# A conv chain on Trainium2: attention's tap weights laid out by TensorE, weight loads and one shift copy moved, weight building spread out

## The edit

The tap weights of attention are no longer loaded in full (504 KB) but as a table of 9 rows with a selection matrix; seven small PE matmuls spread them over the partitions into PSUM, ACT copies them out, POOL multiplies them by the pointwise weights (DVE did), ACT rounds them in three pieces, and DVE's subtraction of the rounded part now stands ahead of the group norm's scales, where it stood behind the normalisation. The three writes of ones into `taps_c` go from DVE to ACT, one of ACT's copies for slab 0 goes to DVE. The second layer's three raw weight loads are issued by the SP queue when x has landed; POOL issued them before, the third one only during slab 2. The copy of `xm` that DVE made for every later slab is made by ACT (`shift_middle`). The transfers that move the centre of slab 1 are issued by ACT. The eight pieces of the weight building stood at blocks 11 to 20 and now stand at blocks 3 to 28.

```diff
...
         raw0_pw, raw0_taps = place("raw0_pw", 2, 3 * C), place("raw0_taps", ATT_PASSES, 3 * C)
+        tap_table = place("tap_table", 3 * C + ATT_PASSES * 128)
+        tap_values, tap_rows = tap_table[0:TAPS, 0:3 * C], tap_table[0:TAPS, 3 * C:].rearrange("p (a b) -> p a b", b=128)
         v_pix = place("v_pix", PAIRS, BLOCKS, 2 * C)
         v_chan = place("v_chan", PAIRS, SLAB)
...
-        PRODUCT_AT, COMBINE_AT = 11, 14
+        PRODUCTS_AT, COMBINES_AT = (3, 7, 15, 23), (11, 19, 25, 28)
...
-        RAW0_LOADS = [(raw0_pw[:, :, :], d["pw0"]), (raw0_taps[:, :, :], d["taps0"])]
+        TABLE_PIECES = [slice(0, 3), slice(3, 6), slice(6, ATT_PASSES)]
...
+            sp.wait_ge(x_in[PAIRS - 1], 16)
+            for load in (small_load(1), taps_load(1, slice(0, SPLIT)), taps_load(1, slice(SPLIT, TAPS))):
+                sp.dma_start(*load).then_inc(raw_loaded[1], 16)
...
                                 sp.wait_ge(slot_free, o - SLOTS + 1)
-                            move_centre(sp, phase, o)
+                            if o > 1:
+                                move_centre(sp, phase, o)
                         else:
                             sp.wait_ge(centre, 2)
                         k, e, h = o % SLOTS, (o // 2) % 2, HALF * (o % 2)
...
-            pool.wait_ge(x_in[PAIRS - 1], 16)
-            pool.wait_ge(raw0_loaded, 16 * len(RAW0_LOADS))
-            raw_load(1, small_load(1))
-            raw_load(1, taps_load(1, slice(0, SPLIT)))
-            pool.wait_ge(t_ready[2], moved(0, 2)[0])
-            raw_load(1, taps_load(1, slice(SPLIT, TAPS)))
-            pool.wait_ge(att_conv, 8)
+            pool.wait_ge(pw0_loaded, 16)
+            for n, at in enumerate(TABLE_PIECES):
+                pool.wait_ge(taps_copied, n + 1)
+                pw = raw0_pw[:, 0 if n < 2 else 1, :].unsqueeze(1).broadcast_to([128, at.stop - at.start, 3 * C])
+                pool.tensor_tensor(raw0_taps[:, at, :], raw0_taps[:, at, :], pw, ALU.mult).then_inc(w_product[0], 1)
+            pool.wait_ge(att_conv, 4)
             for dst, src in ATT_LOADS:
                 pool.dma_start(dst, src).then_inc(att_loaded, 16)
...
                 pe.wait_ge(spread_ready, call + 1)
                 pe.matmul(ps_var, groups[:, :], spread[:, :], start=True, stop=True).then_inc(group_var, 1)
+            pe.wait_ge(tap_table_loaded, 16)
+            for n, at in enumerate(TABLE_PIECES):
+                for p in range(at.start, at.stop):
+                    mm = pe.matmul(bank[n][:, 3 * C * (p - at.start):3 * C * (p - at.start + 1)], tap_rows[:, p, :], tap_values, start=True, stop=True)
+                mm.then_inc(taps_spread, 1)
             pe.wait_ge(first_loaded, 16 * len(FIRST_LOADS))
             norm(NORM0)
...
                 if o:
                     pe.wait_ge(staged, o + 1)
+                    pe.wait_ge(staged_act, o)
                 for k in range(BLOCKS):
...
         def _(act):
+            act.dma_start(tap_table[0:TAPS, :], d["taps0"]).then_inc(tap_table_loaded, 16)
+            act.dma_start(raw0_pw[:, :, :], d["pw0"]).then_inc(pw0_loaded, 16)
             for dst, src in FIRST_LOADS:
                 act.dma_start(dst, src).then_inc(first_loaded, 16)
-            act.wait_ge(x_in[1], 16)
-            for dst, src in RAW0_LOADS:
-                act.dma_start(dst, src).then_inc(raw0_loaded, 16)
...
                     if phase == 0:
                         wait(act, pool_cleared, 1 - part)
-                        act.copy(taps[HALF:HALF + WHOLE, 0, 1, lo:hi], xn[0:WHOLE, 0, lo:hi])
-                        ins = act.copy(taps[HALF + WHOLE:128, 0, 1, lo:hi, 0:W - 1], xn[0:WHOLE, 0, lo:hi, 1:W])
+                        ins = act.copy(taps[HALF:HALF + WHOLE, 0, 1, lo:hi], xn[0:WHOLE, 0, lo:hi])
...
             act.wait_ge(table_loaded, 1)
+            for n, at in enumerate(TABLE_PIECES):
+                act.wait_ge(taps_spread, n + 1)
+                act.copy(flat(raw0_taps[:, at, :]), bank[n][:, 0:3 * C * (at.stop - at.start)]).then_inc(taps_copied, 1)
+                act.wait_ge(first_loaded, 16 * len(FIRST_LOADS))
+                act.copy(taps_c[ONES:128, n], ones_row[ONES:128, :].unsqueeze(1).broadcast_to([128 - ONES, STAGED, W]))
+            for n, at in enumerate(TABLE_PIECES):
+                act.wait_ge(w_product[0], n + 1)
+                act.copy(w_att[:, at, 0, :], raw0_taps[:, at, :]).then_inc(w_rounded[0], 1)
             norm(NORM0)
-            act.wait_ge(w_product[0], 2)
-            act.copy(w_att[:, :, 0, :], raw0_taps[:, :, :]).then_inc(w_rounded[0], 1)
             first_copies(0)
             normalise_x(0, 1)
+            act.wait_ge(parts, 1)
+            move_centre(act, 0, 1)
+
+            def shift_middle(o):
+
+                k, e, h = o % SLOTS, (o // 2) % 2, HALF * (o % 2)
+                act.wait_ge(parts, o // 2 + 1)
+                if o < SLOTS:
+                    act.wait_ge(pool_cleared, SLOTS)
+                else:
+                    act.wait_ge(slot_free, o - SLOTS + 1)
+                act.copy(taps[HALF + WHOLE:128, k, 0, :, 0:W - 1], xm[h:h + WHOLE, e, :, 1:W]).then_inc(staged_act, 1)
+
+            shift_middle(1)
...
                     act.copy(fold_in[:, b % 2, :], ps_att[b % QKV_BANKS][:, 3 * C:6 * C]).then_inc(att_half, 1)
                     if k == 0 and o % 2 and o // 2 + 2 < PAIRS:
                         normalise_x(0, o // 2 + 2)
-                    if b - PRODUCT_AT - 1 in range(0, 2 * BUILD_PIECES, 2):
-                        round_weights(1, (b - PRODUCT_AT - 1) // 2)
+                    if k == 2 and o + 2 < SLABS:
+                        shift_middle(o + 2)
+                    if b - 1 in PRODUCTS_AT:
+                        round_weights(1, PRODUCTS_AT.index(b - 1))
...
                 for part, (lo, hi) in enumerate(PARTS_OF_FIRST):
-                    lo = max(lo, 1)
+                    first, lo = lo, max(lo, 1)
                     dve.tensor_scalar(xn[:, 0, lo:hi, :], x_rows[:, lo:hi, :], gscale[:, 0, 0:1], gshift[:, 0, 0:1], ALU.mult, ALU.add).then_inc(first_normal, 1)
-
-            def ones(slot):
-                then_wait(dve.tensor_copy(taps_c[ONES:128, slot], ones_row[ONES:128, :].unsqueeze(1).broadcast_to([128 - ONES, STAGED, W])))
+                    if phase == 0:
+                        dve.wait_ge(first_normal, part + 1)
+                        dve.wait_ge(pool_cleared, 1)
+                        dve.tensor_copy(taps[HALF + WHOLE:128, 0, 1, first:hi, 0:W - 1], xn[0:WHOLE, 0, first:hi, 1:W])
             dve.wait_ge(cleared, 1)
             for e in range(PAIRS):
                 dve.wait_ge(x_in[e], 16)
                 dve.bn_stats(x_stats[:, e, :], x_pair(e)).then_inc(x_stat, 1)
-                if e < PAIRS - 1:
-                    dve.wait_ge(first_loaded, 16 * len(FIRST_LOADS))
-                    ones(e)
             dve.wait_ge(x_stat, PAIRS)
             channels(NORM0)
             spreads(NORM0)
-            dve.wait_ge(raw0_loaded, 16 * len(RAW0_LOADS))
-            dve.tensor_tensor(raw0_taps[:, 0:6, :], raw0_taps[:, 0:6, :], raw0_pw[:, 0, :].unsqueeze(1).broadcast_to([128, 6, 3 * C]), ALU.mult).then_inc(w_product[0], 1)
-            dve.tensor_tensor(raw0_taps[:, 6, :], raw0_taps[:, 6, :], raw0_pw[:, 1, :], ALU.mult).then_inc(w_product[0], 1)
+            dve.wait_ge(w_rounded[0], len(TABLE_PIECES))
+            dve.tensor_tensor(w_att[:, :, 1, :], raw0_taps[:, :, :], w_att[:, :, 0, :].bitcast(F32), ALU.subtract).then_inc(w_built[0], 1)
             scales(NORM0)
             dve.wait_ge(gn_ready, NORM0 + 1)
-            normalise_first(0)
-            dve.wait_ge(w_rounded[0], 1)
-            dve.tensor_tensor(w_att[:, :, 1, :], raw0_taps[:, :, :], w_att[:, :, 0, :].bitcast(F32), ALU.subtract).then_inc(w_built[0], 1)
...
                     else:
                         dve.wait_ge(slot_free, o - SLOTS + 1)
                     dve.tensor_copy(taps[HALF + WHOLE:128, k, 1, :, 0:W - 1], xh[h:h + WHOLE, e, :, 1:W])
-                    dve.tensor_copy(taps[HALF + WHOLE:128, k, 0, :, 0:W - 1], xm[h:h + WHOLE, e, :, 1:W])
+                if phase == 0 and o == 1:
+                    stage_pair(0, 1)
                 wait_centre_moved(dve, phase, o)
                 shifted(phase, o)
             def stage_pair(phase, e):
                 dve.wait_ge(xn_ready, phase * (PAIRS - 1) + e)
+                if phase == 0 and e >= 2:
+                    dve.wait_ge(staged_act, 2 * e - 3)
                 split_x(xm[:, e % 2], slice(0, 128), e % 2).then_inc(parts, 1)
...
                 dve.tensor_tensor(qk_pairs[:, b % 4, :, 0:C], q_k[0], q_k[1], ALU.add)
                 dve.tensor_tensor(v_pix[:, o // 2, k, C * (o % 2):C * (o % 2 + 1)], halves[0][:, 2 * C:3 * C], halves[1][:, 2 * C:3 * C], ALU.add).then_inc(att_evac, 1)
+            normalise_first(0)
             stage_first(0)
-            stage_pair(0, 1)
             stage(0, 1)
...
```

(20 more changed lines are left out.)

## The program it belongs to

```python
def attention(x):                                   # x: 1 x 48 x 64 x 64 on each core
    qkv = conv2d(x, w_qkv)                          # 1x1, 48 -> 144
    qkv = conv2d(qkv, w_dw, groups=3 * 48)          # 3x3, SAME
    q, k, v = split(qkv, 3, axis=1)                 # 8 heads of 6 channels
    q, k = l2norm(q), l2norm(k)
    attn = softmax(einsum("bhdn,bhen->bhde", q, k) * SCALE)
    return conv2d(einsum("bhde,bhen->bhdn", attn, v), w_proj)

x = x + attention(group_norm(x))
x = x + fft_layer_1(group_norm(x))                  # 1x1 and 3x3 conv to 6 * 48 channels, 8x8 FFT product
x = x + fft_layer_2(group_norm(x))
x = x + scans(group_norm(x))                        # recurrences down, up, right, left
```

## The kernel as it stood

| what | value |
|---|---|
| median of 3 executions (lowest, highest) | 434.0 us (432.48, 443.72) |
| the profiled execution: time, span of its slowest core | 433.28 us, 431.2 us |
| span of the 8 cores | 427.9 to 431.2 us |
| busy over the span: PE, DVE, ACT, POOL | 371.9, 282.7, 196.1, 194.1 us |
| busy from 14 to 66 us: PE, DVE, ACT, POOL | 42.88, 34.52, 22.81, 5.93 us |
| granted TensorE clock from 14 to 66 us, and from 80 to 431 us | 0.97, 0.91 |
| one POOL TENSOR_TENSOR of 128x384 f32 (30 of them, all after attention) | 1072 ns |
| one ACT copy of 128x864 f32 to fp32r (`round_weights`) | about 0.9 us |

### Its profile

How to read it: one execution, slowest core, us unless ns; L and a number is a source line. 1 busy time by engine, 2 the same in 40 slices (tenths; PEclk the granted TensorE clock), 3 DMA queues, 4 the chain that set the end, 5 groups by cost and what they waited for, 6 DMA issues and landing times. The chain is left out here.

```text
span 431.2 us, 14009 instructions; the slowest of 8 cores (427.9 to 431.2 us)
## 1 busy us (share of the span) xinstructions
PE 371.9 (86%) x5082; PEld 330.9 (77%) x5082; DVE 282.7 (66%) x1294; ACT 196.1 (45%) x618; POOL 194.1 (45%) x410
## 2 busy tenths in 40 slices
PE   0588798489999997499999997599999959999996
PEld 0578694389898995389999995389888848889884
DVE  6855952697775658734575658667777736777774
ACT  1534442767755564336765555464137760111110
POOL 4121100054776674052755556145555525555773
PEclk9998998889999997579999998569999987999997
DMA  6567640152222000052222000000000000000011
GB/s 175 170 166 191 160 138 0 26 143 56 68 57 54 17 1 2 0 146 50 64 61 55 16 2 2 0 5 5 4 5 4 5 3 5 4 4 4 27 28 30
DMA packets 16341, 21.01 MB, mean 49 GB/s; under 512 B 9584, under 2 KB 10624, under 8 KB 16240
## 3 DMA queue, kind: packets, MB, share of 16 engines
q1 hardware_dynamic: 13824, 12.38, 11.9%
q0 software_dynamic: 2016, 6.96, 5.6%
q10 hardware_dynamic: 432, 0.78, 0.8%
HBM read 7.72 MB, written 0.79 MB: 20 GB/s over the span
## 5 line engine op out<-in xcount | busy, mean ns | idle before, releaser
L826 PE MATMUL bank<-fronts,w_part 112*128 112x32 bf16 x2298 | 111.7, 182 | 8.6 <-DVE fronts L1507 4.7
L596 POOL TENSOR_TENSOR below<-fronts 112x64 f32<-112x64 f32 x260 | 75.6, 291 | 76.4 <-DVE fronts L1488 56.3
L826 PEld LDWEIGHTS bank<-fronts,w_part 112*128 112x128 bf16 x2298 | 88.2, 98 | 24.2 <-issue 3.3
L849 PE MATMUL bank<-fronts,w_part 112*128 112x64 bf16 (+1 forms) x1155 | 81.7, 199 | 0.0
L1488 DVE TENSOR_TENSOR fronts<-bank,below 112x32 f32<-112x32 f32 x514 | 73.3, 182 | 6.9 <-PE bank L826 3.3
L739 PE MATMUL bank<-w_conv,taps 128*128 128x288 f32 x504 | 77.1, 299 | 0.1
L739 PEld LDWEIGHTS bank<-w_conv,taps 128*128 128x128 f32 x504 | 70.3, 188 | 1.1 <-issue 0.3
L849 PEld LDWEIGHTS bank<-fronts,w_part 112*128 112x128 bf16 x1155 | 53.8, 99 | 0.0
L522 POOL TENSOR_TENSOR qk_lo<-qk_now,qk_hi 128x384 fp32r<-128x384 f32 x30 | 32.0, 1072 | 46.8 <-ACT v_ring L1009 39.7
L866 PE MATMUL bank<-fronts,one_part 112*128 112x128 bf16 (+3 forms) x195 | 43.8, 232 | 0.8 <-ACTq L1103 0.5
L1007 ACT CAST qk_hi<-bank 128x192 fp32r<-128x192 f32 x64 | 21.5, 336 | 45.6 <-PE bank L746 40.4
(11 more groups left out here) (188 smaller groups left out, 659.9 us busy)
## 6 DMA issues: line engine op xcount, KB each, us to landing
taps<-xm SPq DMA_DIRECT2D x19, 160.0 KB, 2.5
taps<-xh SPq DMA_DIRECT2D x31, 80.0 KB, 2.2
raw<-in_raw_small POOLq DMA_DIRECT2D x2, 720.0 KB, 5.9
raw<-in_taps POOLq DMA_DIRECT2D x2, 720.0 KB, 5.8
taps<-xm SPq DMA_DIRECT2D x21, 63.0 KB, 3.0
taps_c<-taps SPq DMA_DIRECT2D x30, 40.0 KB, 2.0
raw<-in_taps POOLq DMA_DIRECT2D x2, 576.0 KB, 5.3
taps_c<-taps SPq DMA_DIRECT2D x30, 36.0 KB, 2.0
```

What stands on the lines that cost most here:

```text
L596: pool.tensor_tensor(below[0:SPAN, s % BELOWS, at:, :], fronts[0:SPAN, s, at:2, 1:1 + U], upper(s, at, 2 - at)[:, :, 1:1 + U], ALU.subtrac ...
L826: mm = pe.matmul(out, w_part[part][0:SPAN, 3 * way + du, :], front[:, :, du:du + U], start=first and du == 0, stop=last and du == 2, skip_ ...
L849: pe.matmul(rest_out(m, part, len(piece)), w_part[order][0:SPAN, 3 * rest_way(run_, m, part) + du, :], front[:, :, du:du + U], start=order ...
```

## Measured

New time over old: 0.9847, so faster.

The changed kernel took 427.68 us (median of 5 executions, lowest 426.02). Its ratio to the kernel before is 0.9847, with a 95% interval of 0.9829 to 0.9866; timed again in a later session it was 0.9840 (0.9821 to 0.9859). On 434.0 us the first ratio is 6.6 us. The median of the kernel before came out at 442.98 us in its 5 executions beside the first timing, since three of them were disturbed, so the ratio is the number to go by, not the difference of the two medians.

What follows compares the result with a forecast made beforehand. Attention's first 66 us were taken as bound by the chain before PE's first block, a late staging transfer and DVE's turn in the middle blocks; 2.0, 2.3 and 1.7 us sum to 6.0, giving 428.0 us, range 424.5 to 432.0.

Steps and rivals of the forecast that it cites:

- The sum: Attention's first 66 us: all terms together save 6.0 us, from 434.0 us to 428.0 us.
- within 2%: Whole kernel: its time stays within 2% of the kernel before, chance 0.81.
- The start: Chain before PE's first block: statistics about 1 us sooner, about 1 us of the weights' remainder hidden; 2.0 us together.
- the way to a slower time: Weights' chain ahead of DVE's scales ends 4 us late, raw loads cost as much again: about 436 us.
- The late transfer: Staging DMA that held DVE 3.78 us and PE 2.30 us: earlier third raw load saves 2.3 us, clock included.
- The crowded blocks: PE's fold waits in the middle blocks: spreading weight building and giving a copy to ACT returns 1.7 us.
- The tight early slabs: Early slabs of attention: weight building pieces now also fall there, allowed for within the 1.7 us term.

## Looking back

### Why the prediction was right in its sum and wrong in its first step

The main cause of the faster kernel is the earlier load of the second layer's raw weights. With the weight building pieces put back the kernel took 0.9876 of the time before; with the loads put back too it took 0.9978: 4.4 us for the loads, give or take 1.4 us, out of 6.6 us in all (ratio 0.9847). Putting them back also put back the later time of two loads of 21 and 128 KB, so the 4.4 us are for the loads of that stretch together. The remaining parts are small: spreading the pieces 1.3 to 1.6 us and the shift copy on ACT 1.2 to 1.3 us, both near the noise of the times, and the new start nothing that they can show.

The sum. Forecast were 6.0 us and 428.0 us; the ratio 0.9847 makes 6.6 us, 427.4 us on a median of 434.0. That the total was so close is luck: the start came out 2.3 us below its term, the loads 2.1 us and the crowded blocks 0.8 to 1.2 us above theirs. The kernel also stayed within 2% of the one before, which had been given 0.81.

The start, forecast as 2.0 us won: this step failed. In the traces it failed in its sign, since PE's first block came 0.8 us later (17.03 us for 16.23, medians of the cores); in the times none of the 2.0 us can be seen, since the kernel that holds the new start alone took 1.0006 of the time before (0.9990 to 1.0021). I had reckoned that DVE, freed of 3 times 0.49 us of ones, would follow x about 1 us sooner, and that the 1.20 us of the subtraction would fall into an idle time. The first was wrong since x landed later: its slowest transfer took 7.2 us instead of 6.0 us on the profiled cores, with 293 KB of other loads beside it instead of 112.5 KB. The last statistics began at 9.32 us, after waiting for x, and at 9.25 us before. That those loads delayed x is read from the traces and was not tried alone. The second was wrong since the subtraction could not start in that idle time: ACT, in program order, waited 2.38 us for constants that now land behind two other loads, wrote ones three times at 0.73 us, and rounded the weights only by about 12.9 us. DVE waited 1.41 us and then ran its 1.21 us ahead of the scales, where it stood squarely on the chain. I had named this chain as the way to a slower time, but gave it no share in the sum. With the ones moved to behind blocks 27, 29 and 31 the first block came at 15.75 us, 1.3 us sooner, which shows that they, with their wait for the constants, were what made it late. Even so only 0.5 us of the 2.0 us was won. A third term stood at nothing without a reason: DVE took over two copies of slab 0 from ACT, 0.35 and 0.28 us, and they stand between the scales and the split of the first rows. From the reciprocal of the scales to PE's first block it took 3.27 us instead of 3.47 us, though the subtraction of 1.20 us had left that stretch.

The late transfer, forecast as 2.3 us: the mechanism, that the third raw weight load holds it back, is borne out by the traces; the term was too small. It measured 4.4 us by the times and 3.0 us between the folds of blocks 4 and 12 in the traces. In the kernel before, an 80 KB staging transfer issued right behind the 576 KB load took 6.3 us to land, and 2.6 us without it. I had kept part of the wait because other loads stay in that stretch. They did not stay: the two of 21 and 128 KB, issued at 28.46 and 28.99 us before, were issued at 23.70 and 24.37 us, ahead of the staging transfer, and the 512 KB one for the DFT at 31.40 us, when it had landed. Slab 3 was staged at 30.32 us with no wait at all. How much of the 4.4 us the two small loads have was not tried. The low clock behind the gap came back with it: 0.50 in the 5 us behind the gap when the load was put back, 1.00 without.

The crowded blocks, forecast as 1.7 us for spreading the weight building and giving the copy to ACT: the mechanism was right, the term rather small. The two together are worth 2.5 to 2.9 us by the times, each with an uncertainty of 1.0 to 1.5 us. Between the folds of blocks 12 and 20 the trace shows 4.5 us. PE's waits for folds fell from 6.8 to 1.3 us on the slowest cores, the 2.3 us of the late transfer among them; with the weight building alone packed again they were 3.5 us. Part was given back later: slab 7's transfer, issued 0.5 us behind the third layer's 720 KB load, took 7.2 us to land, and DVE waited 1.55 to 3.10 us for it where it had hardly waited before. I did not ask what the blocks would run into once they came sooner. The tight early slabs that I feared did cost something: from PE's first block to the fold of block 12 it took 18.9 and 19.3 us in the two profiles of the changed kernel, and 18.5 us with the weight building packed into blocks 11 to 20 again.

How the steps add up: 0.3 us lost at the start (1.0006, within the noise), 1.2 us for the copy, 4.4 us for the loads, 1.3 to 1.6 us for the pieces, 6.6 to 6.9 us in all. The parts were undone one on top of the other, so they must add up to the whole; only the copy was also tried alone, and it gave 1.3 us.

### What to carry to other kernels

A bulk load that nothing needs yet belongs where no small transfer on the critical path is issued behind it, not even one from another engine's queue; look for small transfers whose time to landing equals that of a big one issued just before. Before a load is moved to the front, look at what is loading there: here x, whose slowest transfer took 7.2 us instead of 6.0 us. Work that moves "into idle time" must be traced back to its inputs: an engine in program order that waits for a constant it needs for something unimportant delays all that stands behind it. And when a stretch gets shorter, list the loads that are started by its progress, as the next wait will be there.

### What was not expected of the hardware

- A small transfer was held back almost fully by a load from another engine's queue: 80 KB took 6.3, 7.9 and 7.2 us behind loads of 576, 576 and 720 KB that took 6.6, 6.8 and 7.5 us themselves. In the kernel before it landed 0.3 to 0.4 us behind the load on all 8 cores, and 0.3 to 1.9 us behind it in the kernel with the loads put back.
- The same write of ones, 32x640 f32 to fp32r, took 0.49 us on DVE and 0.73 us on ACT; the shift copy of 32x630 took 0.48 us on DVE and 0.71 us on ACT. The shift copy paid 1.2 to 1.3 us on ACT all the same; the ones made PE's first block 1.3 us later there.
- A wait of 5.03 us on DVE for one transfer made PE idle for 3.10 us, and the granted clock was 0.50 in the next 5 us.
- All that lies behind attention took 364.3 to 365.1 us in eight profiles by the medians of the cores, and 362.8 to 366.5 us on single cores. With the pieces put back, the last product of attention came 2.4 to 3.3 us later in the median core, but the span of the slowest core, which is the metric, grew by 1.2 to 1.7 us.
